# Eight-stage fused block on one core: context keys, linear normalisation, an attention loop and the last stage rearranged

### What does this kernel compute?

```python
# the context's keys and values, for layers 2 and 3 (8 KV heads of 128)
k = rms(ctx @ Wk.T); v = ctx @ Wv.T                  # layer 2
k_, v_ = split(ctx @ Wkv + bkv, 2, axis=-1)          # layer 3, no norm on its keys

# layer 0: linear attention
q = softmax(q, axis=-2) * scale; k = softmax(k, axis=-1)
out = einsum('oc,bcn->bon', Wout, einsum('bhdn,bhen->bhde', k, v) applied to q) + b_out
out = (out - mean(out, axis=1)) * rsqrt(var(out, axis=1) + 1e-05) * g

# layer 3: attention without a mask, 32 heads on 8 KV heads
attn = softmax(einsum('blkgd,bmkd->bkglm', q, k) / sqrt(128)); o @ Wo + bo

# last feed-forward: per-token mixtures of 8 channel scales
routing   = softmax(xf @ gate_w.T)
out = xf * (routing @ in_channel_scale) @ sign(weight).T * (routing @ out_channel_scale) + bias
```

### What does the change do?

- Context stage: layer 3's keys are made once for two tiles, with the weights stationary and 256 tokens moving, so that they come out with channels in the partitions; their copy and their transposes are gone, the bias is added on the way out of PSUM, and one store takes two tiles. Banks, the order of the weight blocks and the waits follow from it.
- Linear stage: the layer norm of a tile moves from VectorE to ScalarE (scale and shift prepared by two more GpSimd operations); the mean's scaling is folded into the subtraction; the variance's scaling moves to GpSimd.
- Plain attention: TensorE's program is written out instead of looped; on VectorE the last slots' softmax pieces move (the same in the attention with RMS norm).
- Last stage: `rts`, `z`, `z_hi`, `z_lo` are doubled; the four banks become two for products and two for input scales; the next group's routing, input scales and `z`, and the transposes and router logits of the group after it, are issued between this group's products.

```diff
+        kts, kts3, vsb = sb("kts", [P, KVH, P]), sb("kts3", [P, KVH, 2 * P]), sb("vsb", [P, 2, KVH, HD])
...
+        LOADED = (0, 1, 2, 3, 6, 7, 4, 5)
...
-        BANK_OF = (0, 1, 2, 3, 4, 5, 2, 3)
+        FIRST_BANK = ({"k2": 0, "v2": 2, "v3": 4}, {"k3": 0, "k2": 4, "v2": 0, "v3": 2})
+        PRODUCTS = {"k2": 0, "v2": 2, "v3": 4}
...
+            def keys3_out(t):
+                wait(dve, "kst3", (t - 1) * 8)
+                for i in range(4):
+                    dve.wait_ge(s["mm"], t * 8 - 2 + i + 1)
+                    nc.vector.tensor_tensor(kts3[:, 2 * i:2 * i + 2, :],
+                                            bank_of("k3", 1, i)[:, :].rearrange("p (h m) -> p h m", h=2),
+                                            bk[:, 2 * i:2 * i + 2].unsqueeze(2).to_broadcast([P, 2, 2 * P]),
+                                            ALU.add).then_inc(s["k3"], 1)
...
-            def keys3_out(t):
-                wait(dve, "kst3", t * 16)
-                for i in range(2):
-                    dve.wait_ge(s["tr3"], t * 2 + i + 1)
-                    nc.vector.tensor_tensor(four(kts, 1, i), trp[i][:, :, :],
-                                            bk[:, 4 * i:4 * i + 4].unsqueeze(2).to_broadcast([P, 4, P]),
-                                            ALU.add).then_inc(s["kt3"], 1)
...
                         entry(it * 3 + u + e)
 
             def tile(t, u, it):
+                if u:
+                    keys3_out(t)
                 if later(t):
                     split(t + 1, 1 - u)
                 mean_squares(t)
-                keys_normed(t)
+                keys_normed(t, u)
                 table_work(t, u, it)
-                keys3_copied(t)
-                values3_out(t)
...
-            def product(t, u, i, name, count):
+            def product(name, t, u, i, column, free, count):
                 if isinstance(t, int) and t == 0:
...
                 for k in range(KC):
                     for j, (a, b) in enumerate(((ct_hi, w_hi), (ct_hi, w_lo), (ct_lo, w_hi))):
-                        mm = nc.tensor.matmul(bank[BANK_OF[i]][:, :], a[:, u, k, :], b[:, k, HALF * i:HALF * i + HALF],
+                        mm = nc.tensor.matmul(bank_of(name, u, i)[:, :], a[:, u, k, :], b[:, k, HALF * column:HALF * column + HALF],
                                               start=k == 0 and j == 0, stop=k == KC - 1 and j == 2)
...
+            def keys3(i, free, count):
+
+                wait(pe, free, count)
+                for half in range(2):
+                    head = 2 * KVW + HD * (2 * i + half)
+                    for k in range(KC):
+                        for j, (b, a) in enumerate(((w_hi, ct_hi), (w_lo, ct_hi), (w_hi, ct_lo))):
+                            mm = nc.tensor.matmul(bank_of("k3", 1, i)[:, 2 * P * half:2 * P * half + 2 * P],
+                                                  b[:, k, head:head + HD], a[:, :, k, :],
+                                                  start=k == 0 and j == 0, stop=k == KC - 1 and j == 2)
+                mm.then_inc(s["mm"], 1)
+
+            def transposes(t, i):
+                pe.wait_ge(s["k2"], t * 2 + i + 1)
+                wait(pe, "kt2", t * 2 + i - 1)
                 for h in range(4):
-                    tr = nc.tensor.transpose(trp[i][:, h, :], ksb[:, layer, 4 * i + h, :], c.ident[:, :])
-                tr.then_inc(s[f"tr{layer + 2}"], 1)
+                    tr = nc.tensor.transpose(trp[i][:, h, :], ksb[:, 4 * i + h, :], c.ident[:, :])
+                tr.then_inc(s["tr2"], 1)
 
             def tile(t, u, it):
-                before, now = (lambda i: t * 2 + i - 1), (lambda i: t * 2 + i + 1)
+                evicted = lambda i: t * 2 + i - 1
                 pe.wait_ge(s["ct_lo"], t + 1)
+                if u:
+                    if isinstance(t, int) and t == 1:
+                        pe.wait_ge(s["w_lo"], BLOCKS)
+                    for i in range(2):
+                        keys3(i, "k2", evicted(i))
+                    for i in range(2):
+                        keys3(2 + i, "v2", evicted(i))
                 for i in range(2):
-                    product(t, u, i, "k2", before(i))
+                    product("k2", t, u, i, i, "v3" if u else "v2", evicted(i))
                 for i in range(2):
-                    product(t, u, 2 + i, "v3", before(i))
+                    product("v2", t, u, i, 2 + i, "k3" if u else "v3", evicted(i))
                 for i in range(2):
-                    product(t, u, 4 + i, "k3", before(i))
+                    product("v3", t, u, i, 6 + i, "k3" if u else "k2", evicted(i) + 2 * u)
                 for i in range(2):
-                    transposes(0, i, "k2", now(i), "kt3", before(i))
-                for i in range(2):
-                    product(t, u, 6 + i, "v2", now(i))
-                for i in range(2):
-                    transposes(1, i, "k3", now(i), "kt2", now(i))
+                    transposes(t, i)
 
             tile(0, 0, None)
             tiles(pe, tile)
...
-            slots(slot, pe)
+            slots(slot, pe, looped=False)
             last_slots()
 
         @block.scalar
...
-        z = sb("z", [P, KC, 4, P])
-        z_hi, z_lo = (sb(x, [P, KC, 4, P], F32R) for x in ("z_hi", "z_lo"))
+        R, rts = sb("R", [P, 4, 3, 32], F32R), sb("rts", [RS, 2, 4, P], F32R)
+        z = sb("z", [P, 2, KC, 4, P])
+        z_hi, z_lo = (sb(x, [P, 2, KC, 4, P], F32R) for x in ("z_hi", "z_lo"))
         osb, y = sb("osb", [P, 4, D]), sb("y", [P, 4, D])
...
-        w_ps = [pb(f"w{i}", [P, 512]) for i in range(4)]
+        out_ps, in_ps = ([pb(f"{x}{i}", [P, 512]) for i in range(2)] for x in ("out", "in"))
         lg_ps = small_ps[:, 0:4 * EXPERTS3].rearrange("p (u e) -> p u e", u=4)
         rt_ps = small_ps[0:RS, :].rearrange("p (u m) -> p u m", u=4)
         many = lambda x: x[:, :].unsqueeze(2).to_broadcast([P, 4, EXPERTS3])
...
               .then_inc(s["sign"], 1)
             dve.wait_ge(s["cleared"], 2)
             routing(0)
+            def scaled_in(g, k):
+                dve.wait_ge(s["in_scale"], g * KC + k + 1)
+                if g >= 2:
+                    dve.wait_ge(s["z_lo"], (g - 2) * KC + k + 1)
+                nc.vector.tensor_tensor(z[:, g % 2, k, :, :], xt[:, g % 2, :, k, :],
+                                        in_ps[k % 2][:, :].rearrange("p (u m) -> p u m", u=4), ALU.mult).then_inc(s["z"], 1)
+
+            def scaled_out(g, u):
+                dve.wait_ge(s["os"], 4 * g + u + 1)
+                dve.wait_ge(s["mm"], 4 * g + u + 1)
+                nc.vector.tensor_tensor(y[:, u, :], out_ps[u % 2][:, :], osb[:, u, :], ALU.mult).then_inc(s["y"], 1)
+                dve.wait_ge(s["bias"], 4 * g + u + 1)
+                dve.wait_ge(s["y"], 4 * g + u + 1)
+                tile = c.X[:, 4 * g + u, :]
+                nc.vector.tensor_tensor(tile, tile, y[:, u, :], ALU.add).then_inc(s["added"], 1)
+
+            for k in range(KC):
+                scaled_in(0, k)
+            stats(2)
+            shift_of(2)
             for g in range(GROUPS):
...
                 if g + 1 < GROUPS:
                     softmax_shift(g + 1)
...
                     dve.wait_ge(s["rtr"], g + 1)
                     routing(g + 1)
                 for u in range(4):
...
+                    scaled_out(g, u)
+                    if u and g + 1 < GROUPS:
+                        scaled_in(g + 1, u - 1)
+                if g + 1 < GROUPS:
+                    scaled_in(g + 1, 3)
+                if g + 3 < GROUPS:
+                    stats(g + 3)
+                    shift_of(g + 3)
 
         @block.scalar
         def _(act):
...
                     tr = nc.tensor.transpose(rt_ps[:, u, :], R[:, u, :, :].rearrange("p a b -> p (a b)").bitcast(F32),
                                              c.ident[:, :])
                 tr.then_inc(s["rtr"], 1)
...
+
+            def in_scale(g, k):
+                if k == 0:
+                    pe.wait_ge(s["rt"], g + 1)
+                    pe.wait_ge(s["cs_lo"], 1)
+                if 4 * g + k >= 2:
+                    pe.wait_ge(s["z"], 4 * g + k - 1)
+                nc.tensor.matmul(in_ps[k % 2][:, :], cs[:, 0, part(k)], rts[:, g % 2, :, :].rearrange("p u m -> p (u m)"),
+                                 start=True, stop=True).then_inc(s["in_scale"], 1)
+
+            def product(g, u):
+                if 4 * g + u:
+                    pe.wait_ge(s["os"], 4 * g + u)
+                nc.tensor.matmul(os_ps[:, :], rts[:, g % 2, u, :], cs[:, 1, :], start=True, stop=True).then_inc(s["os_ps"], 1)
+                if 4 * g + u >= 2:
+                    pe.wait_ge(s["y"], 4 * g + u - 1)
                 for k in range(KC):
...
+                    if u == 0:
+                        pe.wait_ge(s["z_lo"], g * KC + k + 1)
+                    for i, a in enumerate((z_hi, z_lo)):
+                        mm = nc.tensor.matmul(out_ps[u % 2][:, :], a[:, g % 2, k, u, :], sign[:, k, :],
```

(122 more changed lines are left out.)

175 lines of the change are left out of this document (76 added, 99 removed).

### What did one profiled run look like?

The page is one execution under the profiler, slowest core; times in us unless marked ns, Lnnn a source line. Parts: engine busy times, 40 slices in busy tenths (PEclk is TensorE's granted clock), DMA queues, the critical chain, the costliest instruction groups (busy, mean ns, idle before and its releaser), DMA issues. The chain is left out here.

```text
span 3251.5 us, 53455 instructions
## 1 busy us (share of the span) xinstructions
PE 2998.6 (92%) x18640; PEld 2388.0 (73%) x18640; DVE 1956.3 (60%) x3264; ACT 1340.2 (41%) x3568; POOL 1127.4 (35%) x1039
## 2 busy tenths in 40 slices
PE   8999968988867769999999999988999999999978
PEld 6888835555546648888888888767788888888866
DVE  5545389999836556555665656565555455545555
ACT  3222257777744234444444444322333333333333
POOL 0234235555512123333334333344412221222124
PEclk9999979999988979999999999989999999999988
DMA  5333421001020011111111111001111111111101
GB/s 183 98 103 94 145 66 30 22 26 29 13 101 27 1 49 56 43 44 45 43 56 43 49 43 40 17 10 46 43 59 43 57 38 59 48 48 45 36 18 53
DMA packets 171173, 168.20 MB, mean 52 GB/s; under 512 B 10864, under 2 KB 142576, under 8 KB 164512
## 3 DMA queue, kind: packets, MB, share of 16 engines
q1 hardware_dynamic: 170432, 165.80, 16.9%
q10 hardware_dynamic: 608, 0.53, 0.1%
HBM read 127.50 MB, written 38.80 MB: 51 GB/s over the span
## 5 line engine op out<-in xcount | busy, mean ns | idle before, releaser
L912 DVE TENSOR_TENSOR X<-X,at_ps_wo 128x512 f32<-128x512 f32 x128 | 88.0, 688 | 304.0 <-PE at_ps_wo L760 303.9
L671 POOL TENSOR_TENSOR at_prob<-at_prob,at_rc 128x1024 f32<-128x1024 f32 x32 | 61.0, 1905 | 593.4 <-DVE at_rc L926 593.4
L1465 DVE TENSOR_TENSOR at_q_tok<-at_ps_q,at_rr 128x512 f32<-128x512 f32 x128 | 88.2, 689 | 253.2 <-POOL at_rr L1184 253.0
L1352 ACT ACTIVATE at_q_tok<-at_ps_q 128x128 f32<-128x128 f32 x512 | 134.5, 278 | 221.2 <-PE at_ps_q L1228 220.5
L1228 PE MATMUL at_ps_q<-at_wq_hi,at_xt_hi 128*128 128x512 f32 x512 | 214.4, 419 | 10.8 <-DVE at_xt_lo L1505 9.5
L428 PE MATMUL kv_bank<-kv_w_hi,kv_ct_hi 128*128 128x512 f32 x512 | 206.7, 404 | 16.1 <-DVE kv_w_lo L262 16.1
L2685 POOL TENSOR_TENSOR lin_q<-lin_q,lin_qrcp 128x512 f32<-128x512 f32 x128 | 143.9, 1124 | 221.0 <-DVE lin_qrcp L2757 218.6
L1281 PE MATMUL at_ps_wo<-at_wo_hi,at_ot_hi 128*128 128x512 f32 x512 | 211.4, 413 | 6.2 <-DVE X L1461 5.9
L715 PE MATMUL at_ps_q<-at_xt_hi,at_wq_hi 128*128 128x512 f32 x512 | 212.7, 416 | 1.4 <-DVE at_xt_lo L945 1.4
L760 PE MATMUL at_ps_wo<-at_wo_hi,at_ot_hi 128*128 128x512 f32 x512 | 200.6, 392 | 7.5 <-DVE X L912 5.9
L428 PE MATMUL kv_bank<-kv_w_hi,kv_ct_lo 128*128 128x512 f32 x512 | 203.7, 398 | 0.0
(11 more groups left out here) (356 smaller groups left out, 8317.1 us busy)
## 6 DMA issues: line engine op xcount, KB each, us to landing
at_v_raw<-v_scratch SPq DMA_DIRECT2D x256, 128.0 KB, 3.1
v_scratch<-kv_vsb SPq DMA_DIRECT2D x32, 512.0 KB, 3.6
kT_scratch<-kv_kts SPq DMA_DIRECT2D x32, 512.0 KB, 4.1
at_wq_raw<-wq_dram SPq DMA_DIRECT2D x16, 1024.0 KB, 5.2
at_k<-kT_scratch SPq DMA_DIRECT2D x64, 256.0 KB, 2.8
at_wo_raw<-wo_dram SPq DMA_DIRECT2D x16, 1024.0 KB, 5.7
lin_ctx<-ctx_dram SPq DMA_DIRECT2D x30, 256.0 KB, 4.1
X<-wkv_dram SPq DMA_DIRECT2D x6, 1024.0 KB, 10.8
```

The source lines that it names most:

```text
L671: nc.gpsimd.tensor_tensor(half, half, over_keys(rc[:, :]), ALU.mult).then_inc(s["prob"], 1)
L912: nc.vector.tensor_tensor(tile, tile, wo_ps[:, :], ALU.add).then_inc(s["xacc"], 1)
L1352: nc.scalar.activation(q_tok[:, t % 2, h, :], q_ps[t % 2][:, h, :], ACT.Square, accum_out=ssq[:, t % 2, h:h + 1])\
L1465: nc.vector.tensor_tensor(q_tok[:, t % 2, :, :], q_ps[t % 2][:, :, :], rr[:, t % 2, :].unsqueeze(2).to_broadcast([P, GROUP, HD]), ALU.mult)\
```

### How long did it take before?

| | |
|---|---|
| profiled execution | 3253.25 us, span 3251.5 us, granted clock 0.96 |
| busy, share of the span | PE 92%, DVE 60%, ACT 41%, POOL 35% |
| context stage, 22 to 398 us | PE busy 373.56 of 376.00 us, DVE 193.34, clock 1.00 |
| linear stage, 398 to 890 us | DVE busy 441.62 of 492.00 us, PE 422.34, ACT 342.23, POOL 238.89, clock 0.93 |
| plain attention, 2235 to 3112 us | PE busy 859.39 of 877.00 us, clock 0.99 |

### What happened to the run time?

The edit saved 0.55% of the run time.

The changed kernel takes 3231.50 us (median of five, 3227.68 to 3232.57) against 3249.48 us before: ratio 0.9945, 95% interval 0.9931 to 0.9959, 18.0 us less. The profiled span is 3229.8 us after the change and 3251.5 before, at a mean granted clock of 0.962 and 0.960.

| stage | forecast | measured | read from |
|---|---|---|---|
| context | -14 | -4.7 | the next stage's first DMA issue: 412.39 before, 407.65 after |
| linear | -20 | -21.5 | first key maximum to the last query transposes: 489.7 before, 468.2 after |
| plain attention | -1 | -1.6 | signed stage's end to last stage's start |
| last | -14 | +6.7 | first statistics to the end of the span: 105.6 before, 112.3 after |

What follows compares the result with a forecast made beforehand. The prediction took different engines to bound the stages: TensorE the context and last stages, VectorE the linear one. Context 14, linear 20, last 14 and plain attention 1 sum to 49 us less, giving 3200 us, between 3180 and 3224.

Steps and rivals of the forecast that it cites:

- the last stage, forecast 14 us shorter: Last stage: spreading routing, scales and rounding between the products leaves TensorE's own work setting the pace, about 14 us less.
- some 16 us: Last stage: TensorE's own work for one group, said to set the pace in place of 21.0 us per group.
- its 14 us: Context stage: one of two blocks of eight transposes goes from each of 16 tiles, about 14 us less.
- the forecast price: Context stage: a block of eight transposes costs 1.03 us each with overlap into the next matmul, about 0.9 us net.
- the key products cost as good as nothing more, as said: Context stage: new key products, twice the matmuls with half the columns, 0.11 us apart, should cost no more than the old.
- the danger named beside the forecast: Context stage: 256-column matmuls held to 0.23 us, 96 per tile pair, cost 92 us more, time about 3292 us.
- forecast 20 us: Linear stage: three operations leave VectorE, 26 us for 16 tiles; waits hand some back, so 20 us less is counted.
- a forecast of 1: Plain attention: TensorE idles only 18 of 877 us, so the written-out program brings 1 us at most.

### Why the forecast of 49 us less was wrong

The direction was right and the size was not: 18.0 us came, not 49, and the 3231.5 us lie above the range of 3180 to 3224. By the two traces the last stage is 20.7 us short of its forecast and the context stage 9.3, while the linear stage and plain attention came out 2.1 better.

**Main cause: the last stage, forecast 14 us shorter, is 6.7 us longer (105.6 to 112.3 us; 104.2 to 105.6 and 112.3 to 114.6 over all traces of the two forms).** With the old last stage put back into the changed kernel the time falls from 3231.50 to 3220.09 us. The step that failed is the size of TensorE's own work: the forecast put it at "some 16 us" a group, a figure that no run shows, and took the rest of the 21.0 us between two groups as waits that spreading would hide. In those very 21.0 us of the trace before TensorE waited 1.8 us, so that 19.2 were own work. Over the stage, from its first instruction to its last, TensorE took 94.1 us, of which it waited 12.1, and 5.1 of these ahead of the first group's input scales, which the change does not touch. So 82.0 us, 20.5 a group, were own work at the clock that was granted, 0.77 of full speed on average in this stage, and at that clock at most 7 us were there to hide. About 16 us a group (20.5 x 0.77, an estimate) is what the same matmuls would come to at full clock, which the stage does not have: in the changed kernel 42 of its 128 product matmuls began at the lower level, where they start 0.43 us apart and not 0.23.

**What the change added is waits.** TensorE's own work hardly changed (81.6 to 83.7 us in three traces of the old form, 80.4 and 83.8 in two of the new), and its waits rose from 12.1 to 20.1 us (10.1 to 12.1, and 19.2 to 20.1). The rise is the routing: 5.1 us once before, 12.6 us in four waits after. Two things in the new order bear on it. The softmax chain that ends in the routing's transposes had four products to hide behind, 10 to 12 us from the router's last matmul to the transposes, and now has one, about 4 us. And the statistics, shifts and normalisations of a later group now stand as one block in VectorE's and ScalarE's programs in front of the next group's softmax (between the first and the second group's products 5.4 us on VectorE, and on ScalarE 2.93 us before an exponential of 0.21). That these waits are most of the loss is shown by leaving the later groups' routing out: the stage fell by 9.0 us, to 103.3, though VectorE and ScalarE had less work then too. The routing's transposes behind a later product of the group were not tried.

**Why reordering did not bring it back.** TensorE's time from the first product to the last matmul (us, one trace each where no range is given) leaves out the head of the stage, where TensorE's own work is 18.3 or 21.4 us in two traces of the same changed kernel's stage, at a mean granted clock of 0.64 or 0.57:

| last stage | time | waits | own work | granted clock |
|---|---|---|---|---|
| old form, three traces | 66.9 to 68.0 | 5.7 to 6.7 | 60.2 to 62.3 | 0.82 to 0.85 |
| changed, two traces | 76.5, 77.2 | 14.4, 14.8 | 62.1, 62.4 | 0.82, 0.83 |
| softmax of the routing first | 80.3 | 14.7 | 65.7 | 0.76 |
| output scales first | 75.2 | 10.8 | 64.4 | 0.78 |
| both orders | 78.5 | 12.1 | 66.3 | 0.74 |
| both, normalisations spread one behind each product | 73.3 | 9.8 | 63.5 | 0.82 |
| later groups' routing left out | 67.7 | 8.0 | 59.8 | 0.84 |

With the softmax put first, the routing waits went (7.6 to 1.5 us behind the first) and waits for normalised rows and output scales took their place. With the output scales put first, VectorE's output scalings came 2.77 instead of 3.74 us apart, waits fell by some 4 us, and own work rose by 2 at the lower clock. The spread normalisations gave the best order tried, 3 to 4 us shorter than the changed one, but TensorE then waited 5.4 us for the normalised rows themselves, and the stage stayed at 110.7 us, 5 to 6 above the old form. The times of the whole kernel (3229.26 to 3233.27 us) do not tell these orders from the changed one. What decides how much of the time the clock is low in one order and not in another stays open.

**The context stage gave 4.7 of its 14 us** (1.4 to 5.3 over all traces). The forecast took one of two blocks of transposes, about 0.9 us, from each of 16 tiles, and nothing else. The transposes did go at near the forecast price: two tiles take 46.99 instead of 48.48 us, 1.5 less where the forecast had 1.8, and 10.4 us in the seven pairs behind the first. 256-column matmuls in a row of 96 start 0.12 us apart, so that the key products cost as good as nothing more, as said, and the danger named beside the forecast (0.23 us each, 92 us in all) did not come. What the sum left out are the two ends. At the start TensorE waits 4.93 us in place of 2.10 for the rest of the last weight block, as tile 0 now has six products to offer in the meantime, not eight; behind that wait the granted clock was 0.50 until 41.2 us, where it was 1.00 before, and the new matmuls started 0.21 us apart. At tile 1's last transposes TensorE stands 1.7 us behind the kernel before. At the end TensorE is done 8.7 us earlier (its last transposes start at 396.94, not 405.67), but the next stage starts only 4.7 us earlier: it waits for the last 1 MB load of `X` and two stores, of which the store of layer 2's keys lands last, 1.5 us behind the load. With that load issued 5 us sooner the next stage started 1.4 us earlier, little more than the scatter of the traces, and the same store still landed last. Why that store takes 7.7 us to land here, 6.9 with the load sooner, and such a store about 4 in the kernel before, stays open.

**The linear stage was sized right.** Three operations of 0.50 to 0.56 us a tile left VectorE, which is busy 90% of the stage: forecast 20 us, measured 21.5 in the two traces and 21.0 in the kernel that had only this part (3227.38 us). VectorE's busy time fell by 23.3 us, so that nine tenths of it reached the end; ScalarE's 0.81 us and GpSimd's added 0.2 us operations fell into slack.

**Plain attention, written out,** gave 1.6 us against a forecast of 1, and 1.6 to 3.8 over all traces.

### What carries over to other kernels?

Before counting an overlap as gain, take the bounding engine's own busy time in that stage, at the clock it is granted there, from the stage's length: the rest is all that can be hidden at that clock, and it was 7 us here where 14 were counted. When work for a later group is moved next to work of the next one, follow the helper engines' programs in order too: a block that the bounding engine does not need yet can stand in front of one that it waits for. Off-loading an engine that is busy 90% of a stage in which the receivers have slack was the safe part here: nine tenths of the removed time reached the end. And take two traces of one kernel before reading small differences: TensorE's own work in the same last stage came out at 80.4 and 83.8 us, 3.1 of the difference ahead of the first product.

### What did the runs show of the hardware?

- Matmuls of 512 columns start 0.23 us apart at the granted clock of 1.00 and 0.43 at half of it; those of 256 columns 0.12 us apart in a row of 96 at 1.00. The Trainium skill ("TensorE: Matmul & The Clock Gate", section "Wait — 56ns, not 53.3ns?") gives N columns over 1.2 GHz at the low level, and over 2.4 GHz plus about 2.5 ns at the high one: 427 and 216 ns for 512 columns, and by the same formula an estimate of 109 ns for 256 at the high one. The trace agrees at the low level and is about a tenth longer at the high one.
- In the kernel with the normalisations spread the granted clock fell to 0.50 at 3167.75 us, 1.9 us into a run of router matmuls with 8 columns, though TensorE had waited only 0.8 us in the 13 us before. That the small matmuls are the cause is not shown. A group's 32 of them take 3.64 us at the granted clock of 1.00 and 6.83 at 0.50 (both in the kernel before), and 16.9 to 20.9 us of the stage over all traces, a fifth to a quarter of TensorE's own work.
- Two casts and a subtraction on 128x32 elements took 0.17 to 0.19 us each on VectorE alone (the routing of the group before) and 1.2 to 1.3 us while GpSimd added the bias, in the changed kernel's third group. VectorE's timeline, then GpSimd's:

```profile
3195.11 0.18 DVE L2460 RECIPROCAL scaled_rc<-scaled_sm 128x4 f32<-128x4 f32 x1
3195.32 0.19 DVE L2462 TENSOR_TENSOR scaled_logits<-scaled_logits,scaled_rc 128x32 f32<-128x32 f32 x1
3195.55 1.19 DVE L2464 CAST scaled_R<-scaled_logits 128x32 fp32r<-128x32 f32 x1
3196.65 1.32 DVE L2465 CAST scaled_R<-scaled_logits 128x32 fp32r<-128x32 f32 x1
3198.00 1.20 DVE L2467 TENSOR_TENSOR scaled_R<-scaled_logits,scaled_R 128x32 fp32r<-128x32 f32 x1
```

```profile
3194.18 4.97 POOL L2407 TENSOR_TENSOR X<-X,scaled_bias 128x512 f32<-128x512 f32 x4
```

Each of the three took as long as one of the four adds (4.97 / 4 = 1.24 us); the multiplication ahead of them, with two SBUF inputs as well, fell near the end of the first add (3194.18 + 1.24 = 3195.42) and took 0.19 us. The Trainium skill ("SBUF — State Buffer", section "Who interferes with whom") says that a VectorE operation with two SBUF inputs contends with a GpSimd operation that reads SBUF, that a cast can, and, of VectorE's two-port modes, that whoever issues first has the shared ports for its whole instruction while the other is blocked. The trace agrees with it for these three.
